# Softmax attention on eight cores: the whole loop in 64-row matmuls, and the query swap on VectorE

### What does this kernel compute?

```python
# x: (16, 2048, 1024), 16 heads of 64; two sequences per core
q = (x @ Wq.T + bq).reshape(B, S, H, hd).transpose(0, 2, 1, 3)
k = (x @ Wk.T + bk).reshape(B, S, H, hd).transpose(0, 2, 1, 3)
v = (x @ Wv.T + bv).reshape(B, S, H, hd).transpose(0, 2, 1, 3)
q = _apply_rope(q, cos, sin)          # pairs: (xr*c - xi*s, xr*s + xi*c)
k = _apply_rope(k, cos, sin)
scores = softmax(einsum('bhqd,bhkd->bhqk', q, k) / sqrt(D))
out = einsum('bhqk,bhkd->bhqd', scores, v)
return out.transpose(0, 2, 1, 3).reshape(B, S, D) @ Wo.T
```

### What does the change do?

Every matmul of the attention loop now contracts 64 rows. Each 128-row values matmul becomes two halves: in a step the first half of head 0 uses one row group while the first half of head 1 uses the other, and later in the step they trade. A semaphore (`pvh`) separates the two halves of one bank. The query projection and the output projection are threaded in halves too, query on one row group and output on the other, with semaphores (`qmh`, `omh`) where the row group changes. The first halves of the values now stand before the wait for the exponential and the scores, the second halves behind the threaded work; the first two key tiles of a chain are done at kc 2, and the last one at kc 15. The rotation's pair swap in the loop is a VectorE `stream_shuffle` in place of the matmul and of the read of its PSUM bank; the sign went into the sine table. VectorE takes the query's eviction and the residual ahead of the eviction of the values.

```diff
-        def values(i):
-
-            qg, hp, kc = place_of(i)
+        rows2 = (slice(0, 64), slice(64, 128))
+
+        def value_halves(i, rg):
+
+            hp, kc = i // 16 % 8, i % 16
+            if rg != turn[0]:
+                t.wait_ge(sm["pvh"], last("pvh"))
             for hh in range(2):
-                if kc == 0 and i > 0:
+                if kc == 0 and i > 0 and rg == turn[0]:
                     t.wait_ge(sm["nev"], V("nev", (s, i // 16 - 1, hh)))
-                ins = t.matmul(half[4 + hh], v_sb[:, kc, hp, hh * 64:hh * 64 + 128], e_sb[:, i % 4, hh * 512:(hh + 1) * 512],
-                               start=(kc == 0), stop=(kc == NT - 1))
+                r = rows2[hh ^ rg]
+                ins = t.matmul(half[4 + hh], v_sb[r, kc, hp, hh * 64:hh * 64 + 128],
+                               e_sb[r, i % 4, hh * 512:(hh + 1) * 512],
+                               start=(kc == 0 and rg == turn[0]), stop=(kc == NT - 1 and rg != turn[0]))
+            if rg != turn[0]:
+                ins.then_inc(sm["pv"], N("pv", (s, i)))
+            else:
+                ins.then_inc(sm["pvh"], N("pvh"))
...
+        def query_half(qg, r, k):
+
+            cc, rg = k % 8, k // 8
+            if k == 0 and not (qg == 0 and r == 0):
+                t.wait_ge(sm["qev"], V("qev", before_chunk((s, "q", qg + 1, r), 1)))
+            if k == 8:
+                t.wait_ge(sm["qmh"], last("qmh"))
+            ins = t.matmul(half[6], w_q[rows2[rg], cc, r * 128:(r + 1) * 128], slot_x(s, qg + 1)[rows2[rg], cc, :],
+                           start=(k == 0), stop=(k == 15))
...
+        def out_half(qg, r, k):
+
+            cc, rg = (k % 7, 1 - k // 7) if k < 14 else (7, k - 14)
...
+        steps = ((0, 1), (2, 3), (4,), (5,), (6,), (7,), (8,), (9,), (10,), (11,), (12,), (13,), (14,), (15,), (), ())
+        steps_late = ((), (0, 1, 2, 3)) + steps[2:]
...
+        turn = [0]
         for i in range(n_st):
-            t.wait_ge(sm["ex"], V("ex", (s, i)))
+            kc = i % 16
+            ahead = [i - 1] if kc > 2 else []
+            behind = [i - 2, i - 1] if kc == 2 else [i] if kc == 15 else []
             if i + 2 < n_st:
+                for j in ahead:
+                    value_halves(j, turn[0])
+                t.wait_ge(sm["ex"], V("ex", (s, i)))
                 scores(i + 2)
-            if i % 16 == 2:
-                values(i - 2)
-            between(i)
-            if i > 0 and i % 16 != 1:
-                values(i - 1)
-        values(n_st - 1)
+                for j in behind:
+                    value_halves(j, turn[0])
+                between(i)
+                for j in ahead + behind:
+                    value_halves(j, 1 - turn[0])
+                if ahead + behind:
+                    turn[0] = 1 - turn[0]
...
+    PAIRS = [i ^ 1 for i in range(32)]
+
+    def dve_rotate_own(v, key, dst):
+
+        s, kind, g_, c = key
+        v.wait_ge(sm["qev"], V("qev", key))
+        v.stream_shuffle(rt2[:, c % 2, :], raw[:, c % 2, :], PAIRS).then_inc(sm["shf"], N("shf", key))
+        v.wait_ge(sm["shf"], last("shf"))
+        v.tensor_tensor(rt2[:, c % 2, :], rt2[:, c % 2, :], sin_t[:, g_ * 512:(g_ + 1) * 512], ALU.mult
+                        ).then_inc(sm["rope"], N("rope", (key, "t2")))
+        v.wait_ge(sm["rope"], last("rope"))
+        v.wait_ge(sm["pt1"], V("pt1", key))
+        v.tensor_tensor(dst, rt1[:, c % 2, :], rt2[:, c % 2, :], ALU.add).then_inc(sm["rope"], N("rope", key))
...
             if i > 0:
-                evict(i - 1)
+                if (i - 1) // 8 + 1 < NG:
+                    query(i - 1)
                 if (i - 1) // 8 > 0:
                     dve_residual(v, s, i - 1 - 8, 7)
+                evict(i - 1)
+                if (i - 1) // 8 + 1 < NG:
+                    dve_rotate_own(v, (s, "q", (i - 1) // 8 + 1, (i - 1) % 8),
+                                   slot_q(s, (i - 1) // 8 + 1)[:, (i - 1) % 8, :])
```

More of the change, by code:

```diff
@@ L54 @@
     "pt1",
+    "shf",
     "rope",
@@ L59 @@
     "vev",
+    "qmh",
     "qmm",
     "qev",
-    "qpm",
     "st",
     "ex",
+    "pvh",
     "pv",
@@ L67 @@
     "nrm",
+    "omh",
     "om",
@@ L219, in emit @@
     tcs = sb("t_cs", [128, 2, 512], BF16)
-    sels = sb("t_sels", [128, NG, 128], BF16)
+    sels = sb("t_sels", [128, 2, NG, 128], BF16)
     frow = sb("t_frow", [1, 128])
@@ L361, in pool_init @@
         g.affine_select(out=p3[:, :, 0], in_=p3[:, :, 0], compare_op=ALU.not_equal,
-                        fill=-1.0, base=-1, pattern=[[-2, 64]], channel_multiplier=1)
+                        fill=1.0, base=-1, pattern=[[-2, 64]], channel_multiplier=1)
         g.affine_select(out=p3[:, :, 1], in_=p3[:, :, 1], compare_op=ALU.not_equal,
@@ L368, in pool_init @@
         for b in range(NG):
-            s4 = sels[:, b, :].rearrange("p (h i two) -> p h i two", h=2, two=2)
-            g.affine_select(out=s4, in_=s4, compare_op=ALU.not_equal, fill=1.0, base=-32 * b,
-                            pattern=[[0, 2], [-1, 32], [0, 2]], channel_multiplier=1)
+            for k in range(2):
+                for two in range(2):
+                    s4 = sels[:, k, b, :].rearrange("p (h i two) -> p h i two", h=2, two=2)[:, :, :, two]
+                    g.affine_select(out=s4, in_=s4, compare_op=ALU.not_equal,
+                                    fill=-1.0 if (k, two) == (1, 0) else 1.0, base=-32 * b,
+                                    pattern=[[0, 2], [-1, 32]], channel_multiplier=1)
         g.memset(v_sb[:, 6:, :, 64:128], 1.0)
@@ L853, in pe_tables @@
                 t.wait_ge(sm["sin"], V("sin", i - 2))
-            t.matmul(half[4 + i % 2], sels[:, i // 2, :], tcs[:, i % 2, :], start=True, stop=True
+            t.matmul(half[4 + i % 2], sels[:, i % 2, i // 2, :], tcs[:, i % 2, :], start=True, stop=True
                      ).then_inc(sm["frq"], N("frq", i))
@@ new lines, in values_whole, with early_flip @@
+        def values_whole(i):
+            hp, kc = i // 16 % 8, i % 16
+            for hh in range(2):
+                ins = t.matmul(half[4 + hh], v_sb[:, kc, hp, hh * 64:hh * 64 + 128],
+                               e_sb[:, i % 4, hh * 512:(hh + 1) * 512], start=False, stop=(kc == NT - 1))
+            ins.then_inc(sm["pv"], N("pv", (s, i)))
+        def early_flip(qg, r):
+            if r > 1:
+                t.wait_ge(sm["trd"], V("trd", (n, 1, r - 2) if s == 0 else (1, r - 2)))
+            else:
+                t.wait_ge(sm["qev"], V("qev", (s, "q", NG - 1, NCH - 1)))
+            pe_early_flip(t, (n, 1, r - 1) if s == 0 else (1, r - 1))
@@ new lines, in query_half @@
+        def query_half(qg, r, k):
[6 more added lines that the diff above has]
+                           start=(k == 0), stop=(k == 15))
+            if k == 7:
+                ins.then_inc(sm["qmh"], N("qmh"))
+            if k == 15:
+                ins.then_inc(sm["qmm"], N("qmm", (s, "q", qg + 1, r)))
@@ new lines, in out_half @@
+        def out_half(qg, r, k):
+            cc, rg = (k % 7, 1 - k // 7) if k < 14 else (7, k - 14)
+            if r == 0 and (k < 7 or k == 14):
+                t.wait_ge(sm["nrm"], V("nrm", (s, (qg - 1) * 8 + cc)))
+            if k == 0:
+                if qg == 1 and r == 0:
+                    for hf in range(2):
+                        t.wait_ge(sm[f"wo{hf}"], V(f"wo{hf}", n))
+                else:
+                    u = (qg - 1) * 8 + r - 1
+                    t.wait_ge(sm["res"], V("res", (n, s, u // 2, u % 2)))
+            if k in (7, 15):
+                t.wait_ge(sm["omh"], last("omh"))
+            tl, hf = r // 2, r % 2
+            ins = t.matmul(half[7], slot_q(s, qg - 1)[rows2[rg], cc, tl * 128:(tl + 1) * 128],
+                           w_o[rows2[rg], cc, hf * 512:(hf + 1) * 512], start=(k == 0), stop=(k == 15))
+            if k in (6, 14):
+                ins.then_inc(sm["omh"], N("omh"))
+            if k == 15:
+                ins.then_inc(sm["om"], N("om", (n, s, (qg - 1) * 4 + r // 2, r % 2)))
@@ L953, in between @@
+        steps = ((0, 1), (2, 3), (4,), (5,), (6,), (7,), (8,), (9,), (10,), (11,), (12,), (13,), (14,), (15,), (), ())
+        steps_late = ((), (0, 1, 2, 3)) + steps[2:]
         def between(i):
             qg, r, kc = place_of(i)
[L956 to L986, removed]
+            flips = qg == NG - 1 and r > 0 and (s == 0 or r < 5)
@@ L988, in pe_attn_a @@
+            if kc == 0 and flips:
+                early_flip(qg, r)
+            for k in (steps_late if flips else steps)[kc]:
+                if qg + 1 < NG:
+                    query_half(qg, r, k)
+                if qg > 0:
+                    out_half(qg, r, k)
         n_st = NG * NCH * NT
@@ L992, in pe_attn_a @@
         t.wait_ge(sm["ones"], V("ones", s))
+        turn = [0]
         for i in range(n_st):
-            t.wait_ge(sm["ex"], V("ex", (s, i)))
+            kc = i % 16
+            ahead = [i - 1] if kc > 2 else []
+            behind = [i - 2, i - 1] if kc == 2 else [i] if kc == 15 else []
```

(27 more changed lines are left out.)

### What does the profiler show before the change?

The page is one execution under the profiler, slowest core; times in us unless marked ns, Lnnn a source line. Parts: engine busy times, 40 slices in busy tenths (PEclk is TensorE's granted clock), DMA queues, the critical chain, the costliest instruction groups (busy, mean ns, idle before and its releaser), DMA issues.

```text
span 3289.8 us, 48272 instructions; the slowest of 8 cores (3246.4 to 3289.8 us)
## 1 busy us (share of the span) xinstructions
PE 3149.3 (96%) x16066; PEld 1290.1 (39%) x16066; DVE 1453.3 (44%) x2180; ACT 1753.0 (53%) x2001; POOL 727.1 (22%) x838
## 2 busy tenths in 40 slices
PE   4999999998999999999999999899999999999999
PEld 2432222223432222224444444455544544444443
DVE  4735555565735555553222221466665532222121
ACT  4359999993359999993222332345545442222221
POOL 5400000002400000112224321223233432241120
PEclk9999999998999999999999999999999999998888
DMA  9200000124010000147255511511122461551110
GB/s 192 49 1 1 20 33 26 39 77 132 20 26 1 20 33 27 51 91 164 61 122 116 122 52 45 116 65 71 72 72 74 94 142 52 122 124 57 40 43 26
DMA packets 78990, 221.33 MB, mean 67 GB/s; under 512 B 13152, under 2 KB 17312, under 8 KB 78368
## 3 DMA queue, kind: packets, MB, share of 16 engines
q1 hardware_dynamic: 53824, 163.13, 14.7%
q0 software_dynamic: 24928, 55.11, 11.1%
HBM read 204.06 MB, written 69.21 MB: 83 GB/s over the span
## 4 chain that ended last, share of the span: by engine, by line
PE 76%; DVE 7%; ACT 7%; issue 5%; DMA 3%; POOL 2%; DVEq 0%; ACTq 0%; SPq 0%; POOLq 0%
PE wide L1045 14%; PE wide L1024 13%; PE bank L949 11%; PE wide L939 7%; PE bank L1073 7%; ACT e_sb L1602 5%; PE wide L1094 5%; PE bank L1197 4%; PE bank L859 3%; PE bank L959 3%; PE bank L881 3%; PE bank L779 2%; DVE pv_x L1330 1%; PE bank L1094 1%; DMA a_xt<-xin 1%
## 5 line engine op out<-in xcount | busy, mean ns | idle before, releaser
L1602 ACT ACTIVATE e_sb<-wide 128x1024 bf16<-128x1024 f32 x1024 | 1020.7, 1026 | 83.3 <-PE bank L949 37.3
L949 PE MATMUL bank<-e_sb,v_sb 128*128 128x512 bf16 x2048 | 620.2, 381 | 13.2 <-DVE pv_x L1330 9.9
L1045 PE MATMUL wide<-h_sb,w2s 128*128 128x512 bf16 x2048 | 472.4, 391 | 0.0
L1024 PE MATMUL wide<-f_xnT,w1s 128*128 128x512 bf16 x2048 | 470.2, 393 | 2.3 <-ACT h_sb L1608 2.3
L1608 ACT ACTIVATE h_sb<-wide,b1f 128x512 bf16<-128x512 f32 x256 | 175.6, 687 | 500.3 <-PE wide L1024 500.3
L939 PE MATMUL wide<-ring,k_sb 64*128 64x512 bf16 x2048 | 400.6, 387 | 13.4 <-ACT e_sb L1602 12.7
L465 POOL TENSOR_TENSOR rt<-raw,cos_t 128x512 bf16<-128x512 bf16 x128 | 147.1, 1154 | 866.2 <-DVE raw L1368 820.8
L1024 PEld LDWEIGHTS wide<-f_xnT,w1s 128*128 128x128 bf16 x2048 | 205.5, 101 | 261.9 <-issue 78.6
L1045 PEld LDWEIGHTS wide<-h_sb,w2s 128*128 128x128 bf16 x2048 | 203.2, 100 | 244.5 <-issue 62.8
L939 PEld LDWEIGHTS wide<-ring,k_sb 64*128 64x128 bf16 x2048 | 101.9, 93 | 438.6 <-issue 438.6
L1635 ACT ACTIVATE rs_sb<-wide,b2f 128x512 bf16<-128x512 f32 x128 | 87.9, 687 | 342.3 <-PE wide L1045 342.3
(11 more groups left out here) (249 smaller groups left out, 3491.2 us busy)
## 6 DMA issues: line engine op xcount, KB each, us to landing
f_xt<-xs SPq DMA_DIRECT2D x64, 512.0 KB, 4.2
a_xt<-xin SPq DMA_DIRECT2D x48, 512.0 KB, 4.0
xs<-f_xt SPq DMA_DIRECT2D x32, 512.0 KB, 4.9
b_xt<-xs SPq DMA_DIRECT2D x32, 512.0 KB, 3.7
xs<-b_xt SPq DMA_DIRECT2D x32, 512.0 KB, 2.7
yout<-f_xt SPq DMA_DIRECT2D x32, 512.0 KB, 4.4
xs<-a_xt SPq DMA_DIRECT2D x28, 512.0 KB, 2.7
a_xe<-xin SPq DMA_DIRECT2D x16, 512.0 KB, 8.9
```

Source lines behind the costliest of these rows:

```text
L949: ins = t.matmul(half[4 + hh], v_sb[:, kc, hp, hh * 64:hh * 64 + 128], e_sb[:, i % 4, hh * 512:(hh + 1) * 512], start=(kc == 0), stop=(kc ...
L1024: ins = t.matmul(half[fc % 2], f.w1[s][:, c, fc * 128:(fc + 1) * 128], f.xnT[G % 2][:, c, :], start=(c == 0), stop=(c == NCH - 1))
L1045: ins = t.matmul(half[2 + jc % 2], f.w2[s][fc // 8][:, fc % 8, jc * 128:(jc + 1) * 128], f.h[:, fc, :], start=(fc == 0), stop=(fc == NFC - 1))
L1602: a.activation(e_sb[:, i % 4, :], wide[i % 2][:].rearrange("p a b -> p (a b)"), AF.Exp, scale=INV_SCALE_A).then_inc(sm["ex"], N("ex", (s, i)))
```

### How fast was the old version?

| | |
|---|---|
| time, median of 3 runs | 3290.54 us (3277.16 to 3302.24) |
| profiled execution, its own time | 3291.38 us |
| its span on the slowest core | 3289.8 us (cores: 3246.4 to 3289.8) |
| PE busy | 3149.3 us (96%), 16066 matmuls |
| DVE busy | 1453.3 us (44%) |
| ACT busy | 1753.0 us (53%) |
| POOL busy | 727.1 us (22%) |
| mean granted TensorE clock, die 0 and die 1 | 0.990 and 0.975 |
| granted clock in 40 equal slices | nine tenths or more, but eight tenths in the last four |

### What happened to the run time?

Faster: a run takes 3.2% less time than it did.

| | before | after |
|---|---|---|
| time, median of the undisturbed runs | 3290.54 us (3: 3277.16, 3290.54, 3302.24) | 3180.73 us (3: 3175.17, 3180.73, 3192.61) |
| profiled execution, its own time | 3291.38 us | 3175.17 us |
| its span on the slowest core | 3289.8 us (core 4) | 3173.5 us (core 3) |
| PE busy, matmuls | 3149.3 us, 16066 | 3009.5 us, 18822 |
| DVE busy | 1453.3 us | 1470.5 us |

The ratio of after to before is 0.9679, with a 95% interval of 0.9624 to 0.9735: 110 us less by the medians. In some runs, whatever the kernel, the cores of one die are granted a lower clock and the time is longer (the fourth run of before took 3583.11 us, the fourth of after 3537.91 us with one die at 0.84 to 0.85), and every median here is of the other runs, called undisturbed.

What follows compares the result with a forecast made beforehand. TensorE set the attention loops' pace before; after, ScalarE's 0.91 us per exponential is the floor. A chain of 14.6 + 0.4 + 0.3 = 15.3 us saves 64 x 1.95 = 125 us: 3165 us, between 3115 and 3235 us.

Steps and rivals of the forecast that it cites:

- 125 were forecast: Attention loops: 64 chains, each going from 17.25 us to 15.3 us, so 64 x 1.95 = 125 us should go.
- two changes of row size: Attention step on TensorE: of 1.08 us, 0.20 us is lost at two changes between 64 and 128 rows; both go.
- That a pair of 64-row halves costs one slot: TensorE in the attention loops: a 64-row pair sharing the array costs 0.22 us, so the number of slots stays.
- The strongest way to a slower kernel: Traded halves don't overlap: slots 0.30 us, step 1.20 us, kernel some 3415 us; chance of slower by over 1%: 0.06.
- the swap matmul and its eviction wait: Query rotation in the attention loop: both are removed, VectorE (44% busy) takes the shuffle; no separate size given.
- That ScalarE becomes the floor: Attention loop: with TensorE at 0.88 us of slots a step, ScalarE's exponentials set the floor at 0.91 us.
- The chain: The 16 steps in the attention loop: 14.6 us plus some 0.4 and an estimated 0.3 us of waits, 15.3 us.
- a wait at its start: Chain's start: an exponential waits for a buffer, some 0.4 us, where it was 0.6 us before.
- waits between halves: Within a chain: waits between the traded halves on TensorE, an estimated 0.3 us.
- a lower clock under a denser TensorE: Later stages: a denser TensorE might be granted a lower clock, so no more than 125 us was forecast.

Runs made afterwards that it cites:

- the first experiments: Four follow-up kernels (shuffle alone, values whole, threaded work whole, halves on same rows) on one chip, where the kernel before had an undisturbed median of 3275.5 us.

### Why was the prediction right?

The prediction was 3165 us, between 3115 and 3235 us; the kernel took 3180.7 us, 110 us less than before, where 125 were forecast.

**The main cause.** The attention loop got faster because TensorE no longer changes between 64-row and 128-row matmuls. A slot, one 128-row matmul or one pair of 64-row matmuls side by side, costs 0.22 us. Before, every step held two changes of row size, at 0.10 us each: a step with threaded work took 1.08 us for four slots, 0.88 us. After, a step takes 0.91 to 0.93 us, and ScalarE's exponentials set that. Either part put back alone takes the gain away: with only the values in 128 rows the kernel took 3283.5 us, with only the threaded projections in 128 rows 3264.6 us, where the kernel before took 3275.5 us on the same chip. On the cores of die 1, whose clock was 0.99 or more in these runs, the median spans are 3242.2, 3221.5 and 3234.6 us, so with the threaded projections in 128 rows some 13 us are left of the gain, of which the swap alone is worth 8 or 9. In both runs the timeline shows 0.31 to 0.32 us where a change follows a slot of 0.22 us. The page "TensorEngine Tiling (Array Packing)" of the Trainium skill says under Key Properties that changing the tiling mode, and not just the tile, drains TensorE. The trace agrees, and gives the price here: 0.10 us for each change.

**That a pair of 64-row halves costs one slot.** The prediction read this from four scores at the loop's start, where a pair took 0.22 us. It held under load: with half of each exponential left out, a step of four pairs took 0.865 us. It holds only for partners on different rows: with both heads' halves on the same row group a chain took 20.2 us instead of 15.7, and the kernel 3509.5 us (one run) instead of 3180.7. And a threaded half that has no partner at all takes a whole slot: with half of each exponential left out and only the query projection threaded, a step still took 0.86 us. The strongest way to a slower kernel that the prediction named, halves that don't overlap for their weight loads, instruction rate or semaphores, did not come; that run shows that a loss of this size was possible, by the choice of rows. The same page of the Trainium skill says, under Restrictions and Gotchas, that different row tiles cannot access the same PSUM bank simultaneously; the trade is what this asks for, each bank being written from one row group at a time. No run here wrote a bank from both at once.

**That the swap is worth one slot.** The prediction named the swap matmul and its eviction wait without a price. With the shuffle alone the kernel took 3270.2 us for 3275.5, a difference that the noise of the runs could make; but on core 4 a chain of groups 1 and 2 lost 0.22 to 0.25 us. VectorE pays 683 ns for each of 48 shuffles of 128x512 and has the time.

**That ScalarE becomes the floor.** Right: its 16 exponentials of a chain now follow each other without a gap, its part of the chain that ended last went from 7% to 19%, and halving its work took 0.8 to 1.2 us from each chain. The page "ScalarE: Activation LUTs" of the Trainium skill, under What ACT_TABLE_LOAD costs, gives for an activation with immediate operands 186 ns plus 0.833 ns a column, with an overlap of some 93 ns back to back, and an estimate from these figures is 0.95 us from start to start for 1024 columns. The trace shows less, 0.91 us at best and 0.93 us in the chain.

**What was mis-sized.** The chain, the 16 steps of one head pair. It was put at 15.3 us: 14.6 for 16 exponentials at 0.91 us, 0.4 for a wait at its start, 0.3 for waits between halves. It took 15.66 us. The exponentials came every 0.93 us, 14.96 us from the first start to the last end; the wait at the start was 0.71 us, not 0.4. The waits between halves showed once a chain, behind its last key tile, where a second half has nothing between it and its first: 0.54 us for a slot of 0.22, while ScalarE went on without a gap, so they added nothing there. A wait also costs the overlap of two neighbours, 0.1 us, which the sum left out. Before, the wait at the start was 0.58 us; it was expected to shrink and grew. Before, the eviction of the chain before had a part in it: TensorE stood 9.9 us in all (45 times) before values until VectorE had evicted. After, no values waited for the eviction. What ScalarE waits for is TensorE's own order: the values of the chain's first two key tiles are both done in the third step, behind that step's exponential, and the buffer comes free only with their second halves. Doing the first tile's values earlier in that step took the wait to 0.49 us and brought another of 0.22 us for the scores. So a loop of 32 chains gave 46 us instead of 62.

**The rest, and some luck.** The two loops give 92 us on core 4 and on core 3, where 125 were forecast. Core 3 gained another 6.3 us before and between the loops. The medians give 110 us, with an interval from 87 to 124 us (2.65% to 3.76% of 3290.5). So the measured time lies nearer to the forecast than the loops do. In the profiled run of before the cores of die 1 had a mean clock of 0.975, and core 4 spent 59.7 us more behind its loops than in after, where they had 0.994. That clock does not come from the change: with the values put back to 128 rows, in a kernel no faster than before, it was 0.995, and the kernel before itself had 0.993 to 0.996 there in eleven runs beside the first experiments. Those runs give a median span of 3234.6 us for the cores of die 1, against 3134.0 us in after: 101 us, though the two may come from different chips. So some 10 us of the 110 may be such variation between runs; this was not settled. The prediction forecast no more than 125 us for fear of a lower clock under a denser TensorE; in after the granted clock is nine tenths or more in all 40 slices of the span.

### What carries over to other kernels?

Where a loop mixes matmuls of 64 and 128 rows and TensorE sets its pace, count the changes of row size per step; here each cost 0.10 us, a tenth of a step. A 128-row matmul can be written as two 64-row halves at no cost in slots if its neighbour uses the other rows and another bank: four such pairs took 0.865 us. A half without a partner cost a whole slot, and a second half right behind its first 0.54 us instead of 0.22, so other pairs belong between them. One kind of matmul left in 128 rows took the gain back, all of it (values) or all but some 13 us (threaded projections), so such a change is worth testing only when it is complete. The gain ends where the next engine stands: ScalarE's chain of 15.7 us lay 2.2 us under the old chain where two kinds of work were threaded, but only 0.7 us under it where one was.

### What did the runs show of the hardware that was not expected?

- Partners of a pair need not start together. With half of each exponential left out, the query half and the output half started 0.10 us apart at every step (1079.01 and 1079.11), and the step was still 0.865 us.
- A matmul can start before one that stands ahead of it in the program, if it uses the other rows. Once at the eighth and once at the last half of a chain, the query half and the output half share a row group, and a values half that the program has behind both starts between them (after, core 4):

```profile
1121.63 0.37 PE L989 MATMUL bank<-ring,a_wq 64*128 64x512 bf16 x1
1121.70 0.39 PE L960 MATMUL bank<-e_sb,v_sb 64*128 64x512 bf16 x1
1121.85 0.38 PE L1011 MATMUL bank<-a_wo,ring 64*128 64x512 bf16 x1
```

  The two row groups are not independent for all that: with both heads' halves on the same rows each row group had 0.88 us of slots in a step, and the step took 1.27 us.
- Durations of exponentials grew (up to 1142 ns, mean 1050 ns, for 1026 before) while they came more often, every 0.93 us for 1.08 before. The distance between starts is what tells.
